# Attention setup: a shorter bias line, four x buffers, earlier requests for batch 0's stacks, and band tables of later heads over GpSimd's queue

**Trace summary.** One profiled execution on the slowest core, in us unless ns is written; L12 is line 12 of the kernel. 1 busy time (PEld: TensorE's weight loads), 2 busy tenths in 40 slices (PEclk: granted clock), 3 DMA queues, 4 the chain that ended last, 5 costly groups with the idle time before them and its releaser, 6 DMA issues.

```text
span 1945.4 us, 34359 instructions
## 1 busy us (share of the span) xinstructions
PE 1768.2 (91%) x11023; PEld 984.7 (51%) x11024; DVE 678.1 (35%) x1544; ACT 1175.6 (60%) x1444; POOL 423.8 (22%) x248
## 2 busy tenths in 40 slices
PE   6949999999999999999999999999986998999950
PEld 5822222222222222222222388888875887888850
DVE  6642222222222222222222344434462233333336
ACT  2229999999999999999999833332321222222210
POOL 5225000000000000000000041111157856455026
PEclk9969999999999999999999999999988999999985
DMA  5999424334243342433424020000004223122014
GB/s 137 324 229 243 65 32 64 54 42 64 32 64 57 39 64 33 63 57 39 64 36 71 12 76 11 11 11 11 11 18 142 87 99 132 38 86 92 27 43 146
DMA packets 141923, 142.39 MB, mean 73 GB/s; under 512 B 78752, under 2 KB 117024, under 8 KB 137888
## 3 DMA queue, kind: packets, MB, share of 16 engines
q1 hardware_dynamic: 123392, 102.20, 26.0%
q0 software_dynamic: 10416, 36.71, 5.5%
q10 hardware_dynamic: 8080, 3.03, 0.8%
HBM read 99.50 MB, written 42.40 MB: 73 GB/s over the span
## 4 chain that ended last, share of the span: by engine, by line
PE 81%; POOL 4%; DVE 4%; ACT 3%; DMA 3%; issue 3%; SPq 2%; ACTq 1%; DVEq 0%; POOLq 0%
PE psum L1435 25%; PE psum L1419 20%; PE psum L1522 18%; PE psum L1533 9%; PE psum L1542 3%; ACT probs L858 3%; DMA x_stage<-sorted_x_d 2%; POOL y_rows L781 2%; POOL sorted_x_d L755 2%; PE psum L1482 1%; PE psum L1448 1%; ACTq L841 1%; PE psum L1341 1%; DMA x_blk<-in_L_attn_hidden_states 1%; PE psum L1477 1%
## 5 line engine op out<-in xcount | busy, mean ns | idle before, releaser
L858 ACT ACTIVATE probs<-psum 128x1024 f32<-128x1024 f32 x1024 | 946.3, 1104 | 52.6 <-DVE psum L1077 45.9
L1435 PE MATMUL psum<-probs,v_stack 128*32 128x512 f32 x4096 | 547.3, 606 | 0.5 <-ACT probs L858 0.5
L1419 PE MATMUL psum<-q_stack,k_stack 64*128 64x512 f32 x2048 | 458.5, 492 | 22.1 <-ACT probs L858 14.7
L1419 PEld LDWEIGHTS psum<-q_stack,k_stack 64*128 64x128 f32 x2048 | 186.8, 184 | 550.6 <-ACT probs L858 519.0
L1077 DVE TENSOR_TENSOR psum<-psum,band 128x256 f32<-128x256 f32 (+3 forms) x608 | 217.2, 359 | 654.1 <-PE psum L1419 643.4
L1522 PE MATMUL psum<-w_parts,xt_hi 128*128 (+1 forms) x1088 | 353.6, 407 | 8.0 <-issue 4.8
L883 ACT ACTIVATE hidden<-psum 128x512 f32<-128x512 f32 x136 | 81.3, 598 | 324.7 <-PE psum L1522 324.7
L1522 PEld LDWEIGHTS psum<-w_parts,xt_hi 128*128 128x128 f32 x1088 | 203.9, 191 | 60.9 <-issue 16.3
L1522 PE MATMUL psum<-w_parts,xt_lo 128*128 (+1 forms) x544 | 217.4, 400 | 0.0
L722 POOL TENSOR_TENSOR x_res<-x_res,bo_row 128x1024 f32<-128x1024 f32 x8 | 19.2, 2394 | 891.5 <-DMA x_res<-in_L_attn_hidden_states 891.5
L1533 PE MATMUL psum<-w_parts,ht_hi 128*128 (+1 forms) x1088 | 204.8, 289 | 6.5 <-DVE ht_lo L1170 3.3
(11 more groups left out here) (179 smaller groups left out, 1054.3 us busy)
## 6 DMA issues: line engine op xcount, KB each, us to landing
w_raw<-in_L_ffn_W POOLq DMA_DIRECT2D x24, 1024.0 KB, 7.7
k_stack<-k_d SPq DMA_DIRECT2D x64, 256.0 KB
q_stack<-q_d SPq DMA_DIRECT2D x64, 128.0 KB
k_stack<-k_d SPq DMA_DIRECT2D x64, 128.0 KB
k_stack<-far_d SPq DMA_DIRECT2D x64, 112.0 KB
sorted_x_d<-zeros SPq DMA_DIRECT2D x1, 5120.0 KB, 17.5
x_stage<-sorted_x_d SPq DMA_DIRECT2D x37, 128.0 KB, 2.0
sorted_y_d<-y_sb SPq DMA_DIRECT2D x36, 128.0 KB, 1.7
```

The source lines that it names most:

```text
L858: nc.scalar.activation(probs[:, at:at + 2, :], score_buf[BUF[n]], ACT.Exp).then_inc(exp_done, 1)
L1419: last = mm(buf[:, slot, :], k_stack[par][group, kc * P:(kc + 1) * P], q_stack[par][group, at:at + BLK], start=True, stop=True)
L1435: last = mm(p_acc[VCOLS * qb:VCOLS * (qb + 1), :], v_stack[b][:, kc, :], probs[:, c % RING * QB + 2 * half + slot, :], start=kc == 0, stop ...
```

**Timings so far.**

- median of 3 runs: 1950.62 us (1947.56 to 1950.9)
- profiled execution: 1947.19 us, span 1945.4 us
- TensorE busy: 1768.2 us, 91%
- ScalarE busy: 1175.6 us, 60%
- VectorE busy: 678.1 us, 35%
- GpSimd busy: 423.8 us, 22%
- the chain of waits, by engine: PE 81%, POOL 4%, DVE 4%, ACT 3%, DMA 3%, issue 3%, SPq 2%

**Task.**

```python
# x: 2 x 2048 x 256, 16 heads of 16
q, k, v = heads(x @ Wq + bq), heads(x @ Wk + bk), heads(x @ Wv + bv)
scores = einsum('bhqd,bhkd->bhqk', q / 4, k)
bucket = relative_position_bucket(mem - ctx)       # 32 buckets; last one from distance 64 on; 0 for keys ahead
scores = scores + rel_bias[bucket].transpose(2, 0, 1)[None] * 8.0
ctx_out = einsum('bhqk,bhkd->bhqd', softmax(scores), v)
x = layernorm(x + merge(ctx_out) @ Wo + bo)
# feed-forward: a shared gated unit plus the one of 8 experts that argmax(x @ Wg) picks, 256 -> 1024 -> 256
final = sum(where(idx == e, geglu(x, W1[e], W2[e], W3[e]), 0) for e in range(8))
x = layernorm(x + geglu(x, w1s, w2s, w3s) + final)
```

**Modification.** The bias line is written with one copy for buckets 0, one for 1 to 15 and 16 for the rest, and its second part (bias less the far bias) with one subtraction. x has four buffers, and blocks 0 to 3 are requested before the bias line is stored; the fills of far_d come before the stores of block 0. SyncE's and TensorE's loops over the blocks are written out. SyncE requests batch 0's stacks between the stores of blocks 5 and 6, without the waits for the stores of batch 0's blocks. ScalarE's queue requests only head 0's tables, after its last block; those of heads 1 to 15 are requested on GpSimd's queue once the stacks of batch 1 have been, and VectorE waits for them ahead of head 1.

```diff
@@ -70,6 +70,7 @@
 VCOLS = 32
 HALF = INTER // 2
 IC = INTER // P
+X_BUFS = 4
 SLOTS = 3
 WCOLS = CB * INTER
 
@@ -253,6 +254,7 @@
         q_hi, q_lo, k_hi, k_lo = qk_parts.values()
         v_blk = sb("v_blk", [P, JB, EMBD])
         base = sb("base", [64, BATCH, EMBD], FP32R)
+        x_blk += [sb(f"x_blk{i}", [P, JB, EMBD]) for i in range(2, X_BUFS)]
         s_late.close()
         s_attn.close()
         s_bias.close()
@@ -321,8 +323,8 @@
         bias_line_ready = sem("bias_line_ready")
         bias_stored = sem("bias_stored")
         far_ready, far_stored = sem("far_ready"), sem("far_stored")
-        band_loaded = sem("band_loaded")
-        x_loaded = [sem(f"x_loaded{i}") for i in range(2)]
+        band_loaded, later_bands_loaded = sem("band_loaded"), sem("later_bands_loaded")
+        x_loaded = [sem(f"x_loaded{i}") for i in range(X_BUFS)]
         xt_psum = sem("xt_psum")
         xt_high, xt_ready = sem("xt_high"), sem("xt_ready")
         qkv_loaded = [sem(f"{n}_loaded") for n in ("wq", "wk", "wv")]
@@ -343,7 +345,7 @@
         gen_ready, gen_stored = sem("gen_ready"), sem("gen_stored")
         shift_ready, shift_stored = sem("shift_ready"), sem("shift_stored")
         stack_loaded = [sem(f"stack_loaded{b}") for b in range(BATCH)]
-        stacks_cleared = sem("stacks_cleared")
+        stacks_cleared, stacks_requested = sem("stacks_cleared"), sem("stacks_requested")
         scores_ready, band_scores = sem("scores_ready"), sem("band_scores")
         band_added = sem("band_added")
         exp_done = sem("exp_done")
@@ -433,18 +435,26 @@
             engine.dma_start(v_stack[b][:, :, 0:HEAD_DIM],
                              v_d[b * SEQ:(b + 1) * SEQ, bass.ds(h * HEAD_DIM, HEAD_DIM)].rearrange("(t p) f -> p t f", p=P)).then_inc(stack_loaded[b], 16)
 
+        BAND_LOADS = 3 * (P // COPIES)
+
+        def load_bands(engine, heads, loaded):
+            for p0 in range(0, P, COPIES):
+                for first, c0, cols in ((P - 1, 0, P), (2 * P - 1, BAND, P), (LINE + P - 1, P, MAX_DISTANCE)):
+                    toeplitz = bass.AP(tensor=bias_d.tensor, offset=first - p0 + heads.start * (COPIES * GW),
+                                       ap=[[GW - 1, COPIES], [COPIES * GW, len(heads)], [1, cols]])
+                    tables = band[p0:p0 + COPIES, heads.start * TABLE:heads.stop * TABLE].rearrange("p (h c) -> p h c", c=TABLE)
+                    engine.dma_start(tables[:, :, c0:c0 + cols], toeplitz).then_inc(loaded, 16)
+
         block = ctx.enter_context(nc.Block())
 
 
         @block.sync
         def _(sp):
 
-            def fetch_x(t, par):
-                sp.dma_start(x_blk[par][:, :, :], x_blocks[t]).then_inc(x_loaded[par], 16)
-
-            def load_x(t, par):
-                sp.wait_ge(xt_psum, t)
-                fetch_x(t, par)
+            def load_x(t):
+                if t >= X_BUFS:
+                    sp.wait_ge(xt_psum, t - X_BUFS + 2)
+                sp.dma_start(x_blk[t % X_BUFS][:, :, :], x_blocks[t]).then_inc(x_loaded[t % X_BUFS], 16)
 
             def store_qkv(t, par):
                 cols = bass.ds(t * BLK, BLK)
@@ -457,33 +467,30 @@
                 sp.wait_ge(v_evac, t + 2)
                 sp.dma_start(v_d[bass.ds(t * BLK, BLK), :].rearrange("(j p) c -> p j c", p=P), v_blk[:, :, :]).then_inc(v_stored, 16)
 
-            fetch_x(0, 0)
+            load_x(0)
             for dst, src, loaded in zip(raw_qkv, (wq_in, wk_in, wv_in), qkv_loaded):
                 sp.dma_start(dst[:, :, :], src.rearrange("(c p) n -> p c n", p=P)).then_inc(loaded, 16)
+            load_x(1)
             for dst, src in ((bq, bq_in), (bk, bk_in)):
                 sp.dma_start(dst[:, :], src.rearrange("(c p) -> p c", p=P),
                              allow_slow_non_contiguous=True).then_inc(params_loaded, 16)
             sp.dma_start(bv_row[:, :], bv_in.partition_broadcast(P)).then_inc(params_loaded, 16)
-            fetch_x(1, 1)
-            load_x(2, 0)
-            store_qkv(0, 0)
-
+            load_x(2)
+            load_x(3)
             sp.wait_ge(bias_line_ready, 1)
             sp.dma_start(bias_d[:, :, :], bias_line[:, :].unsqueeze(1).to_broadcast([HEADS, COPIES, GW])).then_inc(bias_stored, 16)
-            load_x(3, 1)
-            store_qkv(1, 1)
 
             for c0, c1 in ((0, FAR_STEPS * FAR_BLK - FAR_BLK), (FAR_STEPS * FAR_BLK, FAR_LINE)):
                 gap = far_d[:, :, c0:c1].rearrange("h r (n c) -> (h r) n c", c=P)
                 sp.dma_start(gap, zeros[0:2 * HEADS, 0:P].unsqueeze(1).to_broadcast(list(gap.shape))).then_inc(far_stored, 16)
-            with sp.Fori(1, NBLK // 2 - 1) as i:
-                for par in range(2):
-                    load_x(2 * i + (par + 2), par)
-                    store_qkv(2 * i + par, par)
             sp.wait_ge(far_ready, 2)
             for part, src in enumerate((far_hi[:, :].bitcast(FP32), far_lo[:, :])):
                 far_cols = far_d[:, part, (FAR_STEPS - 1) * FAR_BLK:FAR_STEPS * FAR_BLK].rearrange("h (n c) -> h n c", c=P)
                 sp.dma_start(far_cols, src.unsqueeze(1).to_broadcast([HEADS, FAR_BLK // P, P])).then_inc(far_stored, 16)
+            for t in range(QB + 1):
+                if t + X_BUFS < NBLK:
+                    load_x(t + X_BUFS)
+                store_qkv(t, t % 2)
 
             def load_shift(h, b, loaded=None):
                 for g in range(GROUPS):
@@ -517,23 +524,23 @@
                                  base[lines, b, :].bitcast(FP32).unsqueeze(1).to_broadcast([8, SEQ // EMBD, EMBD])).then_inc(shift_stored, 16)
 
 
-            store_qkv(NBLK - 2, 0)
             store_bound(0)
+            store_qkv(QB + 1, (QB + 1) % 2)
             sp.wait_ge(far_stored, 4 * 16)
             sp.wait_ge(stacks_cleared, 2 * GROUPS * BATCH)
-            sp.wait_ge(qk_stored[0], (NBLK // 2 + 1) * QK_STORES * 16)
-            sp.wait_ge(qk_stored[1], NBLK // 2 * QK_STORES * 16)
-            sp.wait_ge(v_stored, NBLK * 16)
             load_qk(sp, 0, 0, stack_loaded[0])
             load_v(sp, 0, 0)
+            store_qkv(NBLK - 2, 0)
             sp.wait_ge(shift_stored, SHIFT_STORES // 2 * 16)
             load_shift(0, 0)
             store_qkv(NBLK - 1, 1)
             store_bound(1)
-            sp.wait_ge(qk_stored[1], (NBLK // 2 + 1) * QK_STORES * 16)
+            for stored in qk_stored:
+                sp.wait_ge(stored, (NBLK // 2 + 1) * QK_STORES * 16)
             sp.wait_ge(v_stored, (NBLK + 1) * 16)
             load_qk(sp, 0, 1, stack_loaded[1])
             load_v(sp, 0, 1)
+            sp.sem_inc(stacks_requested, 1)
             sp.wait_ge(shift_stored, SHIFT_STORES * 16)
             sp.wait_ge(loose_ready, 1)
             is_loose = sp.value_load(loose[0:1, 0:1], min_val=0, max_val=1)
@@ -671,6 +678,11 @@
                 nc.gpsimd.tensor_tensor(squares[:, 1, :, :], k32[:, :, :], k32[:, :, :], ALU.mult).then_inc(squares_ready, 1)
 
 
+            pool.wait_ge(stacks_requested, 1)
+            pool.wait_ge(bias_stored, 16)
+            load_bands(pool, range(1, HEADS), later_bands_loaded)
+
+
             def fetch(index, mats, slot):
                 for m, src in enumerate(mats):
                     pool.dma_start(w_raw[slot][:, m, :].rearrange("p (c n) -> p c n", c=CB if m < 2 else IC),
@@ -833,15 +845,11 @@
                     evac_qk(2 * i + par)
                     evac_xt(2 * i + (par + 1), 1 - par)
 
-            act.wait_ge(bias_stored, 16)
-            for p0 in range(0, P, COPIES):
-                for first, c0, cols in ((P - 1, 0, P), (2 * P - 1, BAND, P), (LINE + P - 1, P, MAX_DISTANCE)):
-                    toeplitz = bass.AP(tensor=bias_d.tensor, offset=first - p0, ap=[[GW - 1, COPIES], [COPIES * GW, HEADS], [1, cols]])
-                    tables = band[p0:p0 + COPIES, 0:HEADS * TABLE].rearrange("p (h c) -> p h c", c=TABLE)
-                    act.dma_start(tables[:, :, c0:c0 + cols], toeplitz).then_inc(band_loaded, 16)
             evac_qk(NBLK - 2)
             evac_xt(NBLK - 1, 1)
             evac_qk(NBLK - 1)
+            act.wait_ge(bias_stored, 16)
+            load_bands(act, range(0, 1), band_loaded)
 
 
             act.wait_ge(loose_ready, 1)
@@ -953,14 +961,14 @@
             step(ts(rel_t[:, :], rel_t[:, :], rel_t[:, 0:1], BIAS_FACTOR, ALU.subtract, ALU.mult))
             first = bucket_starts()
             far = rel_t[:, BUCKETS - 1:BUCKETS]
-            for n in range(BUCKETS):
-                lo = 0 if n == 0 else P - 1 + first[n]
-                hi = LINE if n == BUCKETS - 1 else P - 1 + first[n + 1]
-                copy(bias_line[:, lo:hi], rel_t[:, n:n + 1].to_broadcast([HEADS, hi - lo]))
-                if n:
-                    lo, hi = LINE + first[n] - 1, GW if n == BUCKETS - 1 else LINE + first[n + 1] - 1
-                    last = ts(bias_line[:, lo:hi], rel_t[:, n:n + 1].to_broadcast([HEADS, hi - lo]), far, None, ALU.subtract)
-            last.then_inc(bias_line_ready, 1)
+            exact = BUCKETS // 2
```

(33 more changed lines are left out.)

**Predicted.** Setup was taken as bound in turn by a late x block, ScalarE's instruction queue and SyncE's transfer issue. Gains 6 + 12 + 4 = 22 us, less 3 given back: 1950.6 - 19 = 1932 us, range 1922 to 1941.

**After the run.** New time over old: 0.9914, so faster.

The changed kernel takes 1932.08 us (median, 1930.43 to 1933.99) against 1949.09 us for the kernel before in the same comparison: ratio 0.9914, 95% interval 0.9898 to 0.993, 17 us less. The profiled execution has a span of 1928.3 us against 1945.4.

The account below looks back on a forecast made before the run.

Parts of the forecast that it names:

- Bias line and x ahead of the bias store: Setup: shorter bias line starts block 0 some 4 to 5 us earlier, block 3's 16.5 us x wait goes; together 6 us.
- ScalarE's issue of band tables: Setup, between two blocks: of ScalarE's 18.4 us issuing band tables, about 12 us were lost and would be gained.
- Batch 0's stacks between stores: End of setup: some 8 us of SyncE's issue goes, about half returns as later stores of blocks 5 and 6; 4 us.
- 3 us given back where the DMA engines are full: 136 to 195 us: other heads' tables, some 2.8 MB, join busy DMA engines before head 1; 3 us lost.
- The strongest way to the other side: Head 1 waits 25 us or more because GpSimd's queue delivers tables slowly or before its stacks; about 1957 us; slower 0.04.
- Everything later only moves: After head 1: all the rest is TensorE's or ScalarE's own work and only shifts, giving 1950.6 - 19 = 1932 us.

**Why the prediction was right, and where its steps were not.**

The forecast was 1932 us, range 1922 to 1941, and 1932.08 was measured. The sum behind it was not right, and that it meets the time to a tenth of a microsecond is luck. 19 us from the setup with nothing changed after head 1 was foreseen. By the traces the changed kernel's lead over the kernel before was 9.3 us at the start of the attention; 1.5 us more grew over the attention (0.1 us a head, in every kernel with the rest of the change and in none without it; why is open), and 6.7 us arose in the routed feed-forward part, whose tiles go through the chosen experts.

The measured outcome has two causes of about equal size. The main one is that ScalarE's 18.4 us of table requests left the last blocks of the setup: with the tables requested there again and everything else kept, the kernel took 1939.3 us (ratio 0.9959 to the kernel before, against 0.9914 for the change), and its attention began no earlier than before. The other is that SyncE's setup loop was written out: done alone in the kernel before, that gave 1941.4 us against 1948.7, ratio 0.9959 (0.9944 to 0.9974), all of it in the routed feed-forward part. There SyncE requests the next x tile 0.88 us after it requests the store of y, and not 1.08, and TensorE's idle time for x tiles fell from 18.6 us to 13.5 with the loop alone and to 12.3 in the change.

- *Bias line and x ahead of the bias store, 6 us.* The direction was right, the size was half. The bias line was ready 4.5 us earlier and the 16.5 us wait for x went, but VectorE waited 7.2 us for block 0's v to be stored, a store requested at 39.6 us behind the bias store and the fills of far_d. TensorE began the projections of block 3 at 55.15 us after and at 58.08 before, 2.9 us; by ScalarE's q of that block, the four profiles with these edits lie 0.9 to 4.1 us ahead of the kernel before. With these parts in place and the tables' issue still between the blocks, the attention did not start earlier at all (first exponential 137.6 us, 137.4 before), since ScalarE's issue stretched to 23.4 us and took the lead back.
- *ScalarE's issue of band tables, 12 us.* Right and a little low: moved alone, it brought the last block 14.8 us forward. The wait was sized rightly, TensorE stood 12.05 us in the kernel before; the sum left out that the granted clock fell during it (0.53 from 100 to 109 us), so that the last block's q and k took 7.7 us and not 5.7.
- *Batch 0's stacks between stores, 4 us net.* This is the step that failed. It was forecast that SyncE's 8 us of issue would come off the end and that half would return as later stores. In the trace the last block was 17.5 us ahead, about what the first two steps had promised (18), and the first exponential only 8.5. VectorE stood 10.0 us until block 6's v was stored, which SyncE could request only at 109.3 us. With the stacks requested after that store the first exponential came at 121.1 us and not at 128.9: the place cost 7.8 us at the start, where a gain of 4 was written. Hence the attention began near 125 us (first score product 124.7) and not at 114. The stores are not all of that gap: with the stacks behind them VectorE had decided at 110.3 us whether exact maxima are needed (the decision on the bound) and still stood 10.0 us before its first work in the attention.
- *3 us given back where the DMA engines are full.* The change itself lost almost nothing at head 1 (lead 9.3 and 9.2 us around it). But the margin was nil: TensorE waited 0.19 us there. The tables were 2.5 MB and not the 2.8 counted. The move of the tables alone lost 14.4 us there and came out 5 us slower than the kernel before, ratio 1.0022 (1.0013 to 1.0032). The strongest way to the other side had named a late head 1, with GpSimd's queue as the cause. What held head 1 back was SyncE's queue: the second of two zero fills of the feed-forward buffers, 0.9 MB behind 5 MB, held it for 33.8 us, and head 1's stacks (the inputs of its score products) stood behind it. With the fills requested after those stacks, the same kernel took 1932.2 us instead of 1952.2 (ratio 0.9919 instead of 1.0022), no slower than the whole change. The early stacks request helps here, since SyncE reaches the fills at 136.9 us and not at 138.7; taken back alone, TensorE waited 10.3 us at head 1, restarted at a granted clock of 0.50, and the kernel took 1938.1 us (0.9953) although its attention began 7.8 us earlier.
- *Everything later only moves.* Wrong by 6.7 us in the routed part, in the direction that filled the gap left by the stacks step.

On the tables' cost: the second fill's issue went from 12.1 to 33.4 us once the tables ran beside it on another engine's queue, with 3 MB of weights requested right behind them. The Trainium skill, page DMA: Bandwidth & Descriptors, section Issuing engines are not separate DMA queues, says that transfers started by scalar, sync and gpsimd run on the same 16 engines and interleave, so that another issuer saves only issue time; by that rule the move frees ScalarE's queue and leaves the transfers' cost in place. The trace agrees with the first half (18.4 us of issue gone from between the blocks), and with the second in kind (21 us more for the fill, of which the weights' share is not parted from the tables').

**What to carry to other kernels.**

An in-order queue has to be read as a schedule: before moving a transfer into a full stretch, list what stands behind it on every queue, and put large fills that nobody needs for long behind the small loads that gate the next stage. A lead gained early is worth only what the next gate lets through, so follow it from event to event instead of trusting the total. A total that comes out as forecast can still hide two errors of 8 to 10 us each.

**What the runs showed that was not expected.**

- A DMA request can hold its issuing queue for nearly as long as a larger transfer ahead of it lasts. The zero fill of 0.9 MB behind one of 5 MB took 11.0, 12.1 or 12.5 us to issue, and 33.4 or 33.8 us where the band tables and the shared unit's weights were in flight beside it; in the kernel before and in the change its issue ended some 5 us before the 5 MB had landed.
- A wait can cost more than its length. After 12.05 us without work TensorE ran its next products at a granted clock of 0.71, after 12.4 us at head 1 at 0.53; each time that added some 2 us.
- After the decision on the bound, VectorE stood 6.69 us in the change and 6.75 us with the tables requested on ScalarE's queue 25 us before it; TensorE started 3.3 us after it in the change. The profile names no releaser. The stand is no constant: with batch 0's stacks requested after block 6's stores it was 10.0 us, and 10.9 with the fills moved as well. In these two the last of head 0's tables landed by 115 and 118 us, which can be after the decisions at 110.3 and 113.5; so a wait for tables can be part of it, and 5 to 7 us remain. Both engines jump over the long branch for exact maxima there. The Trainium skill, page Runtime: NRT & Kernel Launch, section Instruction fetch mechanics, says that a taken branch out of the fetched window has to fetch its target by DMA first; no run here took the branch away, so this is a candidate and not shown. In the kernel before, TensorE waited for the shift rows until 135.91 us, 6.9 us after the decision at 129.00, and a stand of that size would not have shown.
- Writing out a setup loop of SyncE shortened a later loop's gap between two requests from 1.08 to 0.88 us and the kernel by 7 us. The move of the tables with the fills requested later has the 0.88 us gap as well, with that setup loop kept and other lines of SyncE's program changed, and the move of the tables alone has 1.08: it is the form of SyncE's program and not this one loop. Why is open.
